# Attention layer with routed experts: the expert FFN one unit later, and twelve more score products in phase 1

### What does this kernel compute?

```python
x = L0_attn_x                                   # (8, 1024, 256), float32
xn = _layernorm(x)
# attention: 8 batches, 16 heads of 16
q, k, v = ...(xn @ w_qkv)
scores = einsum(q, k) / sqrt(256), causal
out = softmax(scores) @ v
attn = out @ w_o
# routed experts: 8 experts, 2 per token, 1024 rows each
logits = relu(xn @ rw1 + rb1) @ rw2 + rb2
vals, ids = top_k(logits, 2); probs = softmax(vals)
disp = zeros((8, 1024, 256)).at[ids_f, pos_c].add(xr * keep)
h = relu(einsum("enc,ech->enh", disp, ew1) + eb1)
eo = einsum("enh,ehc->enc", h, ew2) + eb2
ffn = (eo[ids_f, pos_c] * probs * keep) summed over the 2 choices
return x + attn + ffn
```

### Which lines change?

The FFN on chunk f is made in unit f + 1. Unit 0 makes only the transposition of chunk 0 (slot 42); unit 31 makes the FFN of chunk 30, and then H0 to H3 of chunk 31 and W0 and W1 of the last batch; S0 and S1 of chunk 31, W2 and W3 follow the last unit. Within a batch, W0 and W1 go into group 0, W2 into group 1, W3 into group 2. Loads and splits of w1 move to groups 2 and 0, those of w2 to groups 0 and 1, with w2's parts in slots 5 to 13 of group 1 (2 to 13 for the first expert). Blocks 14 and 15 of phase 1 make the first twelve S1 products of unit 1 with their maxima, so in unit 0 slot s makes product s + 12, and slots 36 to 47 make none. At the start, the bias copy comes before the statistics of the second block, and TensorE's own wait for that copy is gone (ScalarE, which reads the bias, still waits). Hunks that only rename keys are left out.

```diff
-        WO_AT = [["W0"], ["W1", "W2"], ["W3"], []]
+        WO_AT = [["W0", "W1"], ["W2"], ["W3"], []]
 
         def parts_of(u):
-            b, g = u // NG, u % NG
-            first = ["P"] if u == 0 else []
-            wo = WO_AT[g] if b else []
-            nxt = ["T"] if u + 1 < U else []
-            return first + ["H0", "H1", "H2", "H3"] + wo + ["S0"] + nxt + ["S1"]
+            if u == 0:
+                return [(0, "T")]
+            wo = [(u, k) for k in WO_AT[u % NG]] if u // NG else []
+            f = u - 1
+            mine = [(f, f"H{r}") for r in range(4)] + wo + [(f, "S0"), (u, "T"), (f, "S1")]
+            return mine + ([(u, f"H{r}") for r in range(4)] + [(U, "W0"), (U, "W1")] if u == U - 1 else [])
+        LAST = [(U - 1, "S0"), (U - 1, "S1"), (U, "W2"), (U, "W3")]
...
-        FFN0 = 35
+        CHUNK0 = 42
...
+            if u == 0:
+                return parts, [WORK["T"] if slot == CHUNK0 else 0 for slot in range(NS * HG)]
...
-        EARLY = list(range(6, 14))
+        EARLY = list(range(6, 16))
+        AHEAD = 6 * len(EARLY) - NS * HG
...
+        def w2_slots(b):
+            return ((5, 8, 9, 12), (6, 9, 10, 13)) if b else ((2, 4, 6, 8), (3, 5, 9, 13))
...
+        def ahead(u, slot):
+            return slot + (AHEAD if u == 0 else 0)
...
                 if 0 < u < U - 1:
-                    s, v = f_end(chunk_use(u))
+                    s, v = f_end(chunk_use(u - 1))
                     sp.wait_ge(s, v)
...
-                if g == 1 and b + 1 < B:
+                if g == 2 and b + 1 < B:
                     sp.wait_ge(w2_split, 4 * (b + 1))
                     load_w1(b + 1)
...
-                if g == NG - 1 and b + 1 < B:
-                    sp.wait_ge(w1_split, 4 * (b + 2))
-                    load_w2(b + 1)
+                if g == 0:
+                    sp.wait_ge(w1_split, 4 * (b + 1))
+                    load_w2(b)
...
                     if u == U:
-                        add_wo(B - 1, r, add_done(ADD[(U - 1, "S1")]))
+                        add_wo(B - 1, r, add_done(ADD[(U - 1, "S1")] if r > 1 else ADD[(U, k)] - 1))
...
-                    w2_at = (38, 39, 40, 41) if u == 0 else (5, 9, 13, 17)
-                    if g == 0 and slot in w2_at:
-                        low_w(b, w2_at.index(slot), w2_hi, w2_split, w2h, w2l)
-                    w = slot - SCHEDULE[u][1]["H3"] - 4
-                    if g == NG - 1 and b + 1 < B and 0 <= w < 8 and w % 2 == 0:
-                        low_w(b + 1, w // 2, w1_hi, w1_split, w1h, w1l)
+                    if g == 1 and slot in w2_slots(b)[1]:
+                        low_w(b, w2_slots(b)[1].index(slot), w2_hi, w2_split, w2h, w2l)
+                    if g == 0 and b:
+                        w = slot - SCHEDULE[u][1][(u - 1, "H3")] - 4
+                        if 0 <= w < 8 and w % 2 == 0:
+                            low_w(b, w // 2, w1_hi, w1_split, w1h, w1l)
...
-            for r in range(4):
-                if r == 2:
-                    low_att(B - 1, 1, 1)
-                part(U, f"W{r}")
+            part(U - 1, "S0")
+            low_att(B - 1, 1, 1)
+            part(U - 1, "S1")
+            part(U, "W2")
+            part(U, "W3")
...
-            statistics(1, 1, 1)
             dve.wait_ge(s_load, 16 * 4)
...
             nc.vector.tensor_copy(biasT[:, :], bL[:, 0:9 * MH]).then_inc(c_bias, 1)
+            statistics(1, 1, 1)
...
-                    if u + 1 < U:
-                        reduce(u + 1, slot // HG, slot % HG, (u + 1) % 2, bS1)
+                    if u + 1 < U and ahead(u, slot) < NS * HG:
+                        reduce(u + 1, ahead(u, slot) // HG, ahead(u, slot) % HG, (u + 1) % 2, bS1)
...
-                    s1_chunk(0, i // HG, i % HG, 0, bT)
+                    if i == NS * HG:
+                        pe.wait_ge(qk_ready[1], 192)
+                    s1_chunk(i // (NS * HG), i // HG % NS, i % HG, i // (NS * HG), bT)
...
             pe.wait_ge(rw1_lo, 1)
-            pe.wait_ge(c_bias, 2)
...
                     if k == "M1":
+                        if u == 0:
+                            pe.wait_ge(s1_max, APART + 2 + NS * HG + AHEAD)
...
-                    if u + 1 < U:
-                        s1_chunk(u + 1, s, j, g1, bS1)
+                    if u + 1 < U and ahead(u, slot) < NS * HG:
+                        s1_chunk(u + 1, ahead(u, slot) // HG, ahead(u, slot) % HG, g1, bS1)
...
             av_step(U - 1, NS - 1, NG - 1)
-            for r in range(4):
-                part(U, f"W{r}", 0, WORK["W"])
+            for n, k in LAST:
+                part(n, k, 0, WORK[k[0]])
```

More of the change, by code:

```diff
@@ L268, in g_value @@
             return (g_act, (n + 2) * GA + k + 1) if who == "A" else (g_dve, (n + 2) * GD + k + 1)
-        WO_AT = [["W0"], ["W1", "W2"], ["W3"], []]
+        WO_AT = [["W0", "W1"], ["W2"], ["W3"], []]
         def parts_of(u):
-            b, g = u // NG, u % NG
-            first = ["P"] if u == 0 else []
-            wo = WO_AT[g] if b else []
-            nxt = ["T"] if u + 1 < U else []
-            return first + ["H0", "H1", "H2", "H3"] + wo + ["S0"] + nxt + ["S1"]
-        USES = [(u, k) for u in range(U) for k in parts_of(u)] + [(U, f"W{r}") for r in range(4)]
+            if u == 0:
[5 more added lines that the diff above has]
+        LAST = [(U - 1, "S0"), (U - 1, "S1"), (U, "W2"), (U, "W3")]
+        USES = [key for u in range(U) for key in parts_of(u)] + LAST
         USE = {uk: n for n, uk in enumerate(USES)}
@@ L296, in chunk_use @@
         def chunk_use(u):
-            return USE[(u - 1, "T")] if u else USE[(0, "P")]
+            return USE[(u, "T")]
         ringF = banks[6:8]
@@ L322, in layer_kernel @@
         APART = 1000
-        WORK = {"P": 4, "T": 4, "M": 1, "H": 12, "S": 24, "W": 12}
+        WORK = {"T": 4, "M": 1, "H": 12, "S": 24, "W": 12}
         def widths(slot):
@@ L344, in plan @@
             parts = parts_of(u)
-            total = sum(WORK[k[0]] for k in parts)
+            total = sum(WORK[k[0]] for _, k in parts)
+            if u == 0:
+                return parts, [WORK["T"] if slot == CHUNK0 else 0 for slot in range(NS * HG)]
             own, others = [], []
@@ L353, in plan @@
                 others.append(max(vec, 0.8 + 2.2 * n2 / 256))
-            first = FFN0 if u == 0 else 0
-            if u == 0:
-                total -= WORK["P"]
             level = 0.0
             while True:
-                fill = [max(0, round(max(o, level) - w)) if slot >= first else 0
-                        for slot, (o, w) in enumerate(zip(others, own))]
+                fill = [max(0, round(max(o, level) - w)) for o, w in zip(others, own)]
                 if sum(fill) >= total:
@@ L368, in plan @@
                 extra -= cut
-            if u == 0:
-                fill[FFN0 - 2] += WORK["P"]
             return parts, fill
@@ L375, in schedule @@
             parts, fill = plan(u)
-            m_at = {k: a for k, a in M_AT.items() if k == "M1" or u + 1 < U}
+            m_at = {(u, k): a for k, a in M_AT.items() if k == "M1" or u + 1 < U}
             slots, ends, k, done = [], dict(m_at), 0, 0
@@ L380, in schedule @@
                 while room and k < len(parts):
-                    n = min(room, WORK[parts[k][0]] - done)
+                    n = min(room, WORK[parts[k][1][0]] - done)
                     got.append((parts[k], done, done + n))
@@ L384, in schedule @@
                     room -= n
-                    if done == WORK[parts[k][0]]:
+                    if done == WORK[parts[k][1][0]]:
                         ends[parts[k]] = slot
@@ L397, in after @@
         def after(u, slot, kinds, lag):
-            return [k for k, z in SCHEDULE[u][1].items() if k[0] in kinds and slot == z + lag]
+            return [key for key, z in SCHEDULE[u][1].items() if key[1][0] in kinds and slot == z + lag]
         def unended(u, kinds, lag):
-            return [k for k, z in SCHEDULE[u][1].items() if k[0] in kinds and NS * HG <= z + lag]
+            return [key for key, z in SCHEDULE[u][1].items() if key[1][0] in kinds and NS * HG <= z + lag]
         def att_value(b, gg, c):
@@ L576, in _ @@
                     load_disp(u + 1, (u + 1) % 2)
-                if g == 0:
-                    if u:
-                        s, v = f_end(USE[(u - 1, "S1")])
+                if g == 1:
+                    if b:
+                        s, v = f_end(USE[(u - 2, "S1")])
                         sp.wait_ge(s, v)
@@ L582, in _ @@
                                  ).then_inc(eb2_ld, 16)
-                    if u == 0:
-                        sp.wait_ge(w1_split, 4)
-                        load_w2(0)
-                if g == 1 and b + 1 < B:
+                if g == 2 and b + 1 < B:
                     sp.wait_ge(w2_split, 4 * (b + 1))
@@ L728, in part @@
                 if k[0] == "S":
-                    pool.wait_ge(added, add_done(ADD[(u, k)] - 1))
+                    same = ADD[(u, k)] - (1 if (u, k) == (U - 1, "S1") else 0)
```

(108 more changed lines are left out.)

### What does the profiler show before the change?

The page is one execution under the profiler, slowest core; times in us unless marked ns, Lnnn a source line. Parts: engine busy times, 40 slices in busy tenths (PEclk is TensorE's granted clock), DMA queues, the critical chain, the costliest instruction groups (busy, mean ns, idle before and its releaser), DMA issues.

```text
span 1803.5 us, 35679 instructions
## 1 busy us (share of the span) xinstructions
PE 1720.1 (95%) x12065; PEld 1100.4 (61%) x12065; DVE 1383.7 (77%) x4047; ACT 1157.9 (64%) x2425; POOL 825.0 (46%) x822
## 2 busy tenths in 40 slices
PE   6995999998899999999999999999999999999996
PEld 5874877774455566556555665665565556556654
DVE  6654788766588888888888888888888888888871
ACT  4542545455576777776777677776776677677764
POOL 5652555555433543443444434443533444344443
PEclk9997999998899999999999999999999999999998
DMA  9676555445144555455454545454555445444512
GB/s 323 220 170 200 174 177 167 151 140 142 46 104 68 105 80 103 79 96 95 77 92 75 101 75 101 78 106 77 98 95 96 86 69 101 75 89 78 89 28 36
DMA packets 158598, 196.76 MB, mean 109 GB/s; under 512 B 26619, under 2 KB 133507, under 8 KB 158288
## 3 DMA queue, kind: packets, MB, share of 16 engines
q1 hardware_dynamic: 134192, 172.63, 42.4%
q0 software_dynamic: 24224, 21.85, 8.1%
HBM read 112.80 MB, written 93.91 MB: 115 GB/s over the span
## 4 chain that ended last, share of the span: by engine, by line
PE 82%; DVE 5%; DMA 3%; ACT 3%; issue 3%; SPq 2%; POOL 1%; DVEq 0%; ACTq 0%; POOLq 0%
PE bank L1270 20%; PE bank L1402 15%; PE bank L1423 14%; PE bank L1304 13%; PE bank L1274 6%; PE bank L1275 5%; PE bank L1276 5%; DVE bank L1121 2%; DMA xd<-disp 2%; PE bank L1366 2%; SPq L470 2%; DMA xb<-in_L_attn_x_dram 1%; ACT pt L880 1%; ACT hf L899 1%; PE bank L1283 1%
## 5 line engine op out<-in xcount | busy, mean ns | idle before, releaser
L880 ACT ACTIVATE pt<-bank 128x512 f32<-128x512 f32 (+3 forms) x1536 | 746.0, 493 | 395.1 <-PE bank L1402 367.8
L1121 DVE CUSTOM_DVE_ANT_0 bank<-bank,causal 128x128 f32<-128x128 f32 (+3 forms) x1024 | 502.8, 498 | 180.1 <-PE bank L1304 166.1
L1402 PE MATMUL bank<-qs,ks 98*128 98x512 bf16 (+3 forms) x1536 | 519.3, 338 | 11.2 <-ACT pt L880 6.7
L1304 PE MATMUL bank<-ks,qs 96*128 96x512 bf16 (+3 forms) x1536 | 503.0, 330 | 15.3 <-DVE mxA L1121 6.6
L1124 DVE TENSOR_REDUCE mxB<-bank 128x1 f32<-128x512 f32 x512 | 348.6, 688 | 49.4 <-PE bank L1304 42.6
L1402 PEld LDWEIGHTS bank<-qs,ks 98*128 98x128 bf16 x1536 | 148.6, 97 | 305.8 <-ACT pt L880 217.3
L704 POOL TENSOR_SCALAR_AFFINE_SELECT pt<-pt 128x512 f32<-128x512 f32 x256 | 168.8, 660 | 353.0 <-ACT pt L880 352.7
L1423 PE MATMUL bank<-pt,vh 128*32 128x512 f32 (+3 forms) x3072 | 329.3, 501 | 0.6 <-POOL pt L704 0.6
L726 POOL TENSOR_TENSOR hl<-hf,hh 128x512 fp32r<-128x512 f32 x128 | 163.8, 1279 | 132.3 <-ACT hh L923 132.3
L1304 PEld LDWEIGHTS bank<-ks,qs 96*128 96x128 bf16 x1536 | 150.3, 99 | 50.4 <-DVE mxA L1121 16.9
L1270 PE MATMUL bank<-w2h,hl 128*128 128x256 f32 x512 | 178.4, 348 | 0.0
(11 more groups left out here) (156 smaller groups left out, 3107.5 us busy)
## 6 DMA issues: line engine op xcount, KB each, us to landing
qk_parts<-qst SPq DMA_DIRECT2D x64, 384.0 KB, 2.6
ks<-qk_parts SPq DMA_DIRECT2D x192, 128.0 KB, 4.4
qs<-qk_parts SPq DMA_DIRECT2D x192, 128.0 KB, 7.1
v_ones<-vst SPq DMA_DIRECT2D x64, 256.0 KB
wstage<-in_L_ffn_ew_dram SPq DMA_DIRECT2D x16, 1024.0 KB, 8.5
vh<-v_ones SPq DMA_DIRECT2D x32, 512.0 KB, 3.7
disp<-fill SPq DMA_DIRECT2D x8, 1088.0 KB, 11.9
xd<-disp SPq DMA_DIRECT2D x32, 272.0 KB, 8.6
```

Source lines behind the costliest of these rows:

```text
L880: nc.scalar.activation(pt[s % 2][:, j, 0:nq], bS2[j % 2][:, 0:nq], ACT.Exp, scale=RS).then_inc(exp_done, 1)
L1121: nc.vector.tensor_tensor_reduce(bank, bank, causal[:, 512 - nk:512], 1.0, LOWEST, ALU.add, ALU.max, accum_out=dst).then_inc(s1_max, 1)
L1304: o = mm(bank[:, 0:nk], qs[g][0:KR, qt // 4, j, P * (qt % 4):P * (qt % 4 + 1)], ks[g][0:KR, kc, j, 0:nk], start=True, stop=True)
L1402: o = mm(bank[:, 0:nq], ks[g][0:KR + MROWS, kt // 4, j, P * (kt % 4):P * (kt % 4 + 1)], qs[g][0:KR + MROWS, c, j, q0 - 512 * c:512], start ...
```

### What were the times without the change?

| | us |
|---|---|
| time, median of 3 runs (1798.61 to 1805.55) | 1801.89 |
| the profiled execution: time, span | 1805.22, 1803.5 |
| busy: TensorE (PE) | 1720.1 (95%) |
| busy: VectorE (DVE) | 1383.7 (77%) |
| busy: ScalarE (ACT) | 1157.9 (64%) |
| busy: GpSimd (POOL) | 825.0 (46%) |
| granted TensorE clock, mean | 0.984 of full speed |

### What was predicted before the run?

Phase 1 and the middle units were taken as bound by TensorE, with idle time in unit 0 and the last unit. Terms: -18.5 + 7 + 2.7 - 2 = -10.8 us, about 1791 us, 8 times in 10 between 1780 and 1799.

### Did it help?

New time over old: 1.0037, so close to no change.

The changed kernel takes 1808.94 us (median of 8 runs, 1807.31 to 1811.34) against 1802.22 us before (8 runs): a ratio of 1.0037, 95% interval 1.0025 to 1.0048. It is slower by 6.7 us where 1791 us was forecast.

A forecast was written before the change was run, and what follows sets the result against it.

The forecast's parts named there:

- Middle units do the same work: 0: Units between the first and last: claimed to do the same work as before, so a change of 0 us.
- The rival that was named: Middle units: W0 and W1 together, and w2 parts, cost thirty units 0.7 us each, giving 1812 us; slower given 0.07.
- Unit 0: First unit: taking the FFN out leaves 45 us instead of 63 to 64, minus 18 to 19.
- the last 13 slots: End of unit 0: 13 slots without FFN at about 0.6 us each, 8 us, where they took 28.
- heavier maxima: Unit 0, slots 0 to 34: about 36 us as before, with slightly heavier maxima adding 1 us.
- The twelve early products: Phase 1: twelve products at 0.225 us each add 2.7 us.
- The start: Start of the kernel: first product no longer behind the second block's statistics and the bias copy, minus 2 us.
- The last unit: Last unit: FFN work comes back, 8.9 us of passes if none fits into gaps, taken as plus 7.
- TensorE's slack: Last unit: no maxima to make and slack on TensorE, so moved passes might partly fit into gaps.
- The tail: After the last unit: S0 and S1 of the last chunk fall inside its wait for attention rows; 0 us.
- The higher clock that was hoped for: Tail: W2 and W3 may run at the higher clock, but their adds stand behind S1's; counted within the 0.

### Why was the prediction wrong?

**The step that failed** is "Middle units do the same work: 0". The work is the same, but its neighbours are not. With the FFN one unit later, the split of the next expert's w1 moves from group 3, which has no W part, into group 0, and the new grouping puts W0 and W1 there too, right behind H3. Group 0 then took 44.5 us instead of 42.2 in each of the seven batches that have W parts, 16 us in all. This is the main cause of the slower kernel, and it is shown: with W grouped as before and everything else as changed, group 0 took 41.9 us and the kernel 1790.8 us, 18.2 us less and 0.64% faster than before. That the forecast of 1791 us is met without this one line is partly luck, since other terms were off both ways: in the trace of that kernel unit 0 took 20.9 us less than before and the units behind it 6.6 less, phase 1 took 3.6 more and the last unit and the tail 10.3 more.

**How it costs.** The split makes w1's high half by four copies on ScalarE and its low half by four subtractions on GpSimd, and that each costs was shown by leaving it out. Without either half group 0 took 42.2 us, though both W parts stayed. Without GpSimd's subtractions it took 43.2, without ScalarE's copies 43.5: 1.3 us and 1.0 us. The way from there to TensorE is read from the trace of the changed kernel, and no kernel with W0's add alone moved was tried. ScalarE has the exponentials, four copies of 0.5 to 0.6 us and W0's eviction in a row, 5.1 us in which TensorE waits for exponentials. On GpSimd W0's add waited 2.24 us for that eviction, so two subtractions came out back to back beside VectorE's scaling of the attention rows, which then took 2.87 us instead of 0.42; the maxima behind it were late, and TensorE's next products waited for their banks. The Trainium skill, SBUF — State Buffer, section "SBUF: two separate sides", says that a VectorE instruction with two SBUF inputs and a GpSimd instruction that reads SBUF share a port pair as an exclusive lock: the one that starts first has it for the whole instruction, and the other is blocked entirely. The trace agrees that the scaling is blocked: 2.87 us beside two subtractions, 0.42 with the subtractions left out. That it ended only after the second subtraction, which started 0.8 us after it, does not follow from that rule; in the kernel before, in group 3, it took 1.50 us and ended after the first of four.

**The rival that was named** came close. It priced "W0 and W1 in one unit, and the w2 parts among ACT's and GpSimd's work on h" at 0.7 us in each of thirty units. The W parts were half of the cause, but the other half was w1's split, not w2's: with w1's split alone taken away, and w2's parts left in slots 5 to 13, nothing was left of the surplus. Beside w2's split the pair costs less: in the kernel before, with only the W parts regrouped, W0 and W1 stand beside it, and group 0 took 43.2 us instead of 42.2. And in the changed kernel the price fell on seven units at 2.3 us. The forecast rests on rows of the first and the last unit; none shows what GpSimd and ScalarE do in group 0.

**Unit 0** was forecast at minus 18.5 us and gave minus 20.8 (62.6 to 41.8). By the starts of the exponentials the last 13 slots took 8.0 us, as forecast; the 35 ahead of them, forecast at 37 with heavier maxima, took 33.5 (34.4 before). The twelve early products account for 3.7 of the gain, and cost 3.3 us in phase 1, where 2.7 was forecast: without them the kernel took 1810.1 us in one run against 1808.9, no difference beyond the spread of the runs.

**The start** was to gain 2 us by the earlier bias copy and gained nothing that lasts: the router's first product comes at 34.0 us in the kernel before and between 33.2 and 34.7 in six kernels with the change. TensorE begins earlier, and then stands until the second block is normalized. The chain of the changed kernel there:

```profile
12.90 1.37 ACT wqh L832 x3
...
14.34 4.71 POOL wql L665 x6
19.05 1.00 POOL rstd L649
...
20.08 9.36 DVE xn L1018 x4
```

GpSimd makes the low half of w_qkv before it makes the second block's deviation. The wait that the change removed had another right behind it.

**The last unit** was forecast at plus 7 and took plus 8.2 (33.1 to 41.3): nearly all of the 8.9 us of passes that were moved there. The row of 43 us from which the forecast took TensorE's slack began in unit 30. In the last unit itself TensorE was busy for 31.7 of 33.1 us, so that there was room for 1.4 us.

**The tail** was forecast at 0 and grew by 1.7 us. In the kernel before it is the last attention rows that set it; now it is a line of adds into the output, each of which waits until the one before has landed:

```profile
1779.35 4.27 DMA out_dram<-wob
...
1784.77 4.90 DMA out_dram<-wob
...
1790.58 0.09 POOL out_dram L738
...
1791.63 1.89 POOL attl L715
...
1793.71 3.85 DMA out_dram<-eo,tok
...
1798.14 0.98 POOL out_dram L722
...
1799.75 1.17 POOL out_dram L722
```

W0's add, W1's add, S0's add and S1's add follow one another; only then come W2 and W3. The low half of the last attention rows (attl), which W2 and W3 need, stands on GpSimd behind S0's add too: ScalarE had made the high half by 1790.50, and attl began at 1791.63. The higher clock that was hoped for came only in part: the granted clock was 0.60 over W2 and W3 (0.50, which is 1.2 GHz, before), after TensorE had stood for 5.88 us. The forecast saw that W2 stands behind S1, but not that S0 stands behind W0 and W1. This reading rests on the chain; a kernel with these adds loosened was not tried.

### What carries over to other kernels?

When a stage is moved by one step in a pipeline whose steps differ, list for each kind of step what every engine now does in the same slots, and read the rows of that kind of step, not only those of the first and last ones: here one line that put two parts beside a split turned a gain of 11 us into a loss of 7. Equal work for TensorE is no proof of equal time; the room on ScalarE, GpSimd and VectorE is local. A wait that is removed is worth only the time to the next one behind it.

### What did the runs show of the hardware that was not expected?

VectorE's scaling of 128x256 float32 values with two inputs took 0.42 us alone. In unit 8 it took 2.87 and 2.92 us, in the changed kernel and without ScalarE's copies, beside two GpSimd subtractions that followed each other: it ended only after the second, not after the first. In the kernel before, beside four subtractions in a row in group 3, it took 1.50 us and ended after the first (unit 11: subtractions from 928.98 us, scaling from 929.05). What decides between the two is open. The pair of subtractions took 3.02 us right behind W0's add, and also there with W grouped as before, where the scaling had long ended; away from the add a pair took 2.54 us.
